# Four-stage layer kernel: the key and value move queued ahead of weight loads, its copies placed after the projections' work of slots 1 and 2

## What was changed

SyncE's queue: a head's output weights and the key and value move now stand ahead of the loads of two weight matrices of a later head. ScalarE: both halves of the copies are issued one slot further on (first half in slot 1 instead of 0), respectively at the end of the same slot (second half, slot 2), behind the projections' activations and the weight splits of that slot. Nothing else is altered.

```diff
             def load(h, b):
 
+                load_output_weights(h - 2)
+                move_kv(h - 2)
                 load_weights(h, 0)
                 load_weights(h, 1)
-                load_output_weights(h - 2)
-                move_kv(h - 2)
                 load_weights(h, 2)
                 load_weights(h, 3)
                 load_decays(h - 1, 1 - b)
...
                 for s in range(NG):
                     if attention:
-                        if s in (0, 2):
-                            copy_v(h, s // 2)
-                            decay_k(h, b, s // 2)
                         if s == 3:
                             act.wait_ge(ow_in, 16 * (h + 1))
...
                             for n in STAGES[at]:
                                 weight_high(g, pair, n)
+                    if attention and s in (1, 2):
+                        copy_v(h, s - 1)
+                        decay_k(h, b, s - 1)
```

## What the kernel has to compute

```python
# layer 0 attention: 32 heads of 128, batch 2, 512 tokens each, float32
qkv = silu(x @ qkv_w.T)            # -> q, k, v of each head
gate = sigmoid(x @ gate_w.T)
for blk in blocks:                 # kv: 128x128 state of a head
    intra = ((q @ k.T) * diag_decay) @ v
    inter = (q * q_decay) @ kv
    kv = kv * block_decay + (k * k_decay).T @ v
attn = rms_norm(intra + inter) * norm_w
x = layernorm(x + (gate * attn) @ out_w.T)
```

## Baseline

| | before |
|---|---|
| median of 3 runs | 3376.61 us |
| the profiled execution's own time | 3381.89 us |
| its span in the trace | 3379.9 us |
| TensorE (PE) busy | 2965.6 us, 88% |
| VectorE (DVE) busy | 2235.0 us, 66% |
| GpSimd (POOL) busy | 1951.2 us, 58% |
| ScalarE (ACT) busy | 1589.1 us, 47% |

### One profiled run, no edit

The page is one execution under the profiler, slowest core; times in us unless marked ns, Lnnn a source line. Parts: engine busy times, 40 slices in busy tenths (PEclk is TensorE's granted clock), DMA queues, the critical chain, the costliest instruction groups (busy, mean ns, idle before and its releaser), DMA issues. The chain is left out here.

```text
span 3379.9 us, 55470 instructions
## 1 busy us (share of the span) xinstructions
PE 2965.6 (88%) x15712; PEld 2566.7 (76%) x15712; DVE 2235.0 (66%) x3421; ACT 1589.1 (47%) x3145; POOL 1951.2 (58%) x1524
## 2 busy tenths in 40 slices
PE   6777777887777777978999999999999999996998
PEld 4666666666666666757999899989989899985786
DVE  5555555665555555766777777777777777776555
ACT  3333333333333333324666666666666666663222
POOL 6555555555555555523666666666666666664665
PEclk8888889988888888989999999999999999998999
DMA  2222222222222222303666666656665666556551
GB/s 94 84 84 76 84 84 84 73 76 70 81 84 84 83 77 84 103 24 109 208 203 200 195 203 200 206 190 205 202 205 192 203 201 203 195 195 190 162 142 54
DMA packets 310073, 464.10 MB, mean 137 GB/s; under 512 B 30464, under 2 KB 220928, under 8 KB 305792
## 3 DMA queue, kind: packets, MB, share of 16 engines
q1 hardware_dynamic: 272336, 328.37, 32.9%
q10 hardware_dynamic: 37680, 135.02, 10.1%
HBM read 293.41 MB, written 169.87 MB: 137 GB/s over the span
## 5 line engine op out<-in xcount | busy, mean ns | idle before, releaser
L1603 ACT ACTIVATE b_prob<-b_s_ps,b_shift 128x1024 f32<-128x1024 f32 x256 | 285.8, 1117 | 346.5 <-DVE b_shift L1753 339.2
L82 PE MATMUL b_pj_kq<-b_w_hi,xT_hi 128*128 128x384 f32 x1008 | 352.0, 349 | 24.4 <-DVE b_nat L1729 22.2
L83 PE MATMUL b_pj_kq<-b_w_lo,xT_hi 128*128 128x384 f32 x1008 | 343.2, 341 | 0.0
L84 PE MATMUL b_pj_kq<-b_w_hi,xT_lo 128*128 128x384 f32 x1008 | 343.1, 340 | 0.0
L1759 DVE STREAM_TRANSPOSE b_blocks<-b_prob 128x1024 f32<-128x1024 f32 x256 | 317.2, 1239 | 27.5 <-ACT b_prob L1603 27.1
L82 PE MATMUL a_pj<-xT_hi,b_w_hi 128*128 128x512 f32 x128 | 70.1, 547 | 299.3 <-ACT a_v_T L616 289.2
L1525 POOL TENSOR_TENSOR b_pT_lo<-b_pT_lo,b_pT_hi 128x1024 fp32r<-128x1024 f32 x128 | 304.9, 2404 | 18.8 <-ACT b_pT_hi L1592 18.6
L1510 POOL TENSOR_TENSOR b_rstd<-b_mean_sq,power 128x4 f32<-128x4 f32 x128 | 128.9, 1007 | 321.3 <-DVE b_mean_sq L1739 314.8
L1525 POOL TENSOR_TENSOR pT_lo<-pT_lo,pT_hi 128x1024 fp32r<-128x1024 f32 x128 | 305.0, 2405 | 13.1 <-ACT pT_hi L1592 13.1
L1753 DVE TENSOR_REDUCE b_shift<-b_s_ps 128x1 f32<-128x1024 f32 x256 | 306.8, 1199 | 2.3 <-PE b_s_ps L84 2.3
L82 PEld LDWEIGHTS a_pj<-xT_hi,b_w_hi 128*128 128x128 f32 x128 | 31.5, 246 | 318.6 <-ACT a_v_T L616 279.2
(11 more groups left out here) (333 smaller groups left out, 9948.1 us busy)
## 6 DMA issues: line engine op xcount, KB each, us to landing
bounce<-b_blocks ACTq DMA_DIRECT2D x256, 512.0 KB, 3.4
pT_lo<-bounce SPq DMA_DIRECT2D x512, 128.0 KB, 3.1
b_pT_lo<-bounce SPq DMA_DIRECT2D x512, 128.0 KB, 2.8
kv_bounce<-a_kv_blocks SPq DMA_DIRECT2D x128, 256.0 KB, 4.6
a_kv_raw<-kv_bounce SPq DMA_DIRECT2D x32, 1024.0 KB, 4.8
b_w_raw<-in_w SPq DMA_DIRECT2D x32, 768.0 KB, 5.2
b_w_raw<-in_w SPq DMA_DIRECT2D x95, 256.0 KB, 3.2
a_w_raw<-in_w SPq DMA_DIRECT2D x32, 256.0 KB, 3.1
```

The lines of the kernel that those rows point to most:

```text
L82: pe.matmul(out, w_hi, x_hi, start=first, stop=False, skip_group_check=partial)
L83: pe.matmul(out, w_hi, x_lo, start=False, stop=False, skip_group_check=partial)
L84: return pe.matmul(out, w_lo, x_hi, start=False, stop=last, skip_group_check=partial)
L1603: act.activation(prob[t % 2][:, :], s_ps[t % 2][:, :], ACT.Exp, bias=shift[:, t:t + 1], accum_out=row_sum[:, t:t + 1]).then_inc(exp_done, 1)
```

## Forecast, written ahead of the run

The prediction took layer 0 attention to be bound by TensorE. Per head, 9.6 us of wait and 2.2 us of slow clock over 30 heads gave 354 us, so 3376.6 - 354 = 3022 us, range 3000 to 3060 us.

## Timing with the edit

The edit saved 10.7% of the run time.

The changed kernel took 3015.86 us (median of 4 runs, 3014.27 to 3017.77) against 3376.82 us before: ratio 0.8932, 95% interval 0.8916 to 0.8947. That is 361 us less; 354 had been forecast.

The account below looks back on a forecast made before the run.

Parts of the forecast that it names:

- TensorE is what bounds the stage, and the 9.6 us per head vanish whole: Layer 0 attention: TensorE's wait for the kept first product, 9.6 us per head over 30 heads (289.2 us), should go entirely.
- The move goes out some 12 us sooner and lands before it is asked for: SyncE's queue: the key and value move, issued at about 699 instead of 711.74, lands near 711.
- The copies are asked for later, in slot 1, "so" the wait goes: ScalarE: the copy is asked for only in slot 1, some 5 us further on, so the 9.6 us wait goes.
- The clock gives 2.2 us per head back: TensorE after each wait: 4.5 us of slow work per head would take half at full clock, saving 2.2 us.
- VectorE and GpSimd, dense in the shorter stage, may bring up to 30 us of small waits: Shortened 996 us stage: VectorE 79% and GpSimd 74% busy, new waits up to 1 us per head, 30 us.
- The way to the other side, weights that come late behind the move: Weight loads behind the move arrive late; TensorE waits 12.2 us per head, 78 us more, 3455 us; chance of slower 0.015.

## Afterwards

### Why the prediction was right, and which term was mis-sized

The main cause is the order of the queue. In layer 0 each head's transposed keys and values stood finished for 12.9 us while the queue waited, at two weight loads ahead of their move, for a weight split on GpSimd. ScalarE, which works in program order, then waited for their read-back in the first of a step's eight slots. Only behind that could it copy TensorE's first product out of its bank (the kept product), and TensorE stood until it had: 289.2 us over 30 heads. The idle time also brought TensorE's clock down, which cost 79.5 us more of busy time. With the queue order changed alone the kernel took 3015.55 us, with the whole change 3015.86, from 3376.82 before (3380.49 beside the run of the queue order alone).

- **TensorE is what bounds the stage, and the 9.6 us per head vanish whole.** Right: the wait is absent from the trace after, and TensorE is busy in 899.75 of 900 us.
- **The move goes out some 12 us sooner and lands before it is asked for.** Right: it is issued 0.03 us after the second transpose ends, at 611.55 us, and is back by about 622.4, 10.9 us after its issue, where 12.2 us to the copy had been reckoned.
- **The copies are asked for later, in slot 1, "so" the wait goes.** This step was not needed. With the copies left in slots 0 and 2 and the new queue order, ScalarE asked about 1.6 us after the blocks had come, and the time was that of the whole change. What the later place gives is slack, some 9 us in place of 1.6, as ScalarE asks 7 us later (5 had been reckoned); no time. Alone, with the old queue order, it gives 0.9407 of the time before (3180.21 us): the wait shrinks, but moves to the sigmoids of the projection, from there to VectorE's addition, and so to TensorE's output bank (79.8 us). The two parts do not add up, since both shorten the same wait: 200 us and 365 us alone, against the 3380.49 us beside them, and 361 us together against 3376.82.
- **The clock gives 2.2 us per head back.** Right in kind, too small in size: this is the term that was mis-sized. TensorE's busy time fell by 79.5 us between the two profiled executions, 2.65 us for each of 30 heads and 13.5 us more in all than the 66 that were reckoned. (By the medians the gain is 361 us against the 354 of the sum; the profiled pair lies 367.7 us apart, which the 289.2 us of waits and these 79.5 us fill.) The slow stretch had been taken as 4.5 us, from stretches that begin at 683.00 us, 2.2 us after TensorE had resumed. The timeline of the kernel before shows it from 680.84 to about 686.6, 5.7 us, in which matmuls of 512 columns start every 0.43 us, against 0.23 afterwards:

```profile
680.84 0.79 PE L82 MATMUL a_pj<-xT_hi,b_w_hi 128*128 128x512 f32 x1 [9.61 <-ACT a_v_T L616]
...
686.13 0.63 PE L82 MATMUL a_c_ps<-e_hi,e_lo 128*128 128x512 f32 x1
686.55 0.47 PE L83 MATMUL a_c_ps<-e_hi,e_lo 128*128 128x512 f32 x1
686.86 0.40 PE L84 MATMUL a_c_ps<-e_hi,e_lo 128*128 128x512 f32 x1
687.09 0.40 PE L82 MATMUL a_y_ps<-a_ow_hi,a_ga_hi 128*128 128x512 f32 x1
```

  Thirteen matmuls at 0.43 in place of 0.23 us are 2.6 us, which is the measured term. That idle time itself does it was shown with no transfer in the gap: with ScalarE held busy ahead of the kept product, so that TensorE stood 8.3 us in each of 31 steps, the granted clock fell to 0.50 at a DMA share of 0.00, and TensorE was busy 63.7 us longer.
- **VectorE and GpSimd, dense in the shorter stage, may bring up to 30 us of small waits.** They did not: VectorE is busy 729.55 of 900 us, and yet TensorE waits for it only once between 60 and 1000 us, for 1.5 us. The six short waits for the accumulator at the end of the stage (5.6 us) are in the kernel before as well (5.5 us). Only the upper end of the range rested on this, not the sum.
- **The way to the other side, weights that come late behind the move.** It did not happen, and for another reason than the one given (that the weights are wanted late). The move holds the queue only until its read is issued at 617.70, and the loads could not have gone out then in either order: they wait for GpSimd's split, which ends near 622.2. They are issued 10.9 us after the second transpose ends in both kernels (709.68 after 698.81, and 622.40 after 611.52), so the move in front of them costs them nothing, and TensorE has no wait on a weight after the first head.

### What to carry to other kernels

A queue that issues in program order passes every wait on to what stands behind it: look at when the data of a late transfer was ready, and which semaphore the issue ahead of it waited for. Put the transfer that the bound engine needs soonest ahead of those that are only prefetches. When a copy is placed later instead, follow what stands behind it on its own engine, not only the one that reads it; and reckon a wait of TensorE as its length plus the slow stretch behind it, read from the matmul spacing from the first matmul behind the wait on, over several steps and not one.

### What the runs showed of the hardware

The granted clock has two levels in these traces, 1.00 and 0.50, which are 2.4 and 1.2 GHz; at the lower one matmuls of 512 columns start every 0.43 us instead of every 0.23.

Averaged over the steps, gaps of 9.6, 8.3 and 2.9 us cost 2.65, 2.05 and 1.2 us of extra busy time each (79.5 over 30, 63.7 and 37.4 over 31). A gap of 4 us had not been expected to cost more than 0.5. These means hide that equal gaps do not cost the same. With ScalarE held by 6 extra copies nearly all gaps last 2.8 to 2.9 us; behind 21 of the 31 the clock falls to 0.50 for seven or eight matmuls, and behind the other 10 it stays at 1.00. With 11 extra copies the gaps last 8.3 us, and behind them 7 and 12 slow matmuls alternate from step to step. So the length of a gap alone does not set its price; what else does is left open by these runs.

The fall does not come at a fixed time after the work stops either. With the 11 copies TensorE stood idle from about 648.5, and the clock was at 0.50 in the stretch from 652; with the 6 copies it was 1.00 to the end of a gap at 636.08 and 0.50 in the stretch from 638, with TensorE at work. In the kernel before, TensorE stood from 671.2, and the clock was still 1.00 in the stretch that ends at 676.

The Trainium skill, TensorE: Matmul & The Clock Gate, section HAM oscillation, describes a kernel in which a transfer is awaited again and again and each burst of matmuls starts at the low clock; the trace of the kernel before agrees: behind each of its 30 waits nine to fourteen matmuls are slow (for 5.7 us from 680.84, at a clock of 0.50). Behind the short gaps of 2.9 us it is so in 21 of 31 steps.
